# Reading q and v from a PSUM bank in one attention pass, with a new order of work on five engines

**Profile.** One profiled execution on the slowest core, in us unless ns is written; L12 is line 12 of the kernel. 1 busy time (PEld: TensorE's weight loads), 2 busy tenths in 40 slices (PEclk: granted clock), 3 DMA queues, 4 the chain that ended last, 5 costly groups with the idle time before them and its releaser, 6 DMA issues. The chain is left out here.

```text
span 342.9 us, 4282 instructions; the slowest of 8 cores (337.9 to 343.1 us)
## 1 busy us (share of the span) xinstructions
PE 273.0 (80%) x1442; PEld 189.2 (55%) x1442; DVE 271.7 (79%) x402; ACT 182.7 (53%) x418; POOL 224.6 (66%) x135
## 2 busy tenths in 40 slices
PE   2884689789787889398889788969578988879793
PEld 1331334344335466365847566849346887669582
DVE  4537999999979699999964379985548999999543
ACT  2389898989677891572332754023266105443251
POOL 2421458669698994949995898407833840899475
PEclk9987699989999999879999999989969999999898
DMA  5804014222223321011000000000000000000002
GB/s 142 222 1 127 1 31 86 70 60 92 65 86 70 79 66 40 31 45 50 0 0 2 1 2 0 0 2 1 0 2 0 0 2 1 2 0 4 0 0 61
DMA packets 8341, 12.37 MB, mean 36 GB/s; under 512 B 950, under 2 KB 3638, under 8 KB 8192
## 3 DMA queue, kind: packets, MB, share of 16 engines
q1 hardware_dynamic: 8320, 12.11, 13.0%
HBM read 11.52 MB, written 0.59 MB: 35 GB/s over the span
## 5 line engine op out<-in xcount | busy, mean ns | idle before, releaser
L649 POOL TENSOR_TENSOR weighed<-hs,c_sb 128x1024 f32<-128x1024 f32 x32 | 83.3, 2616 | 27.2 <-DVE hs L844 18.3
L1246 PE MATMUL bank<-q_arena,early 128*128 128x128 f32 (+2 forms) x472 | 87.4, 338 | 7.8 <-DVE q_arena L532 2.7
L844 DVE TENSOR_TENSOR_SCAN hs<-d_a,bank 128x1024 f32<-128x1024 f32 x32 | 72.3, 2277 | 5.7 <-ACT d_a L1122 3.0
L1246 PEld LDWEIGHTS bank<-q_arena,early 128*128 128x128 f32 x472 | 64.9, 193 | 20.2 <-issue 4.8
L1246 PE MATMUL bank<-weighed,early 128*128 128x512 f32 x112 | 56.7, 637 | 2.8 <-POOL weighed L649 1.8
L1246 PEld LDWEIGHTS bank<-late,q_arena 128*128 128x128 f32 x388 | 47.5, 196 | 10.5 <-issue 6.1
L1246 PE MATMUL bank<-late,q_arena 128*128 128x128 f32 (+1 forms) x388 | 49.2, 279 | 3.6 <-ACT q_arena L1234 2.1
L1122 ACT ACTIVATE d_a<-q_arena,middle 128x511 f32<-128x511 f32 x64 | 41.8, 710 | 13.1 <-DVE hs L844 13.1
L691 POOL TENSOR_TENSOR q_arena<-q_arena 128x512 f32<-128x512 f32 x25 | 31.7, 1268 | 12.5 <-DVE q_arena L1008 10.1
L1246 PEld LDWEIGHTS bank<-weighed,early 128*128 128x128 f32 x112 | 20.8, 201 | 27.0 <-issue 20.0
L1140 ACT ACTIVATE b_u<-q_arena 128x256 f32<-128x256 f32 x80 | 33.6, 494 | 0.1
(11 more groups left out here) (168 smaller groups left out, 411.8 us busy)
## 6 DMA issues: line engine op xcount, KB each, us to landing
c_sb<-c_rows SPq DMA_DIRECT2D x32, 256.0 KB, 3.3
late<-in_late SPq DMA_DIRECT2D x1, 1061.0 KB
q_xin<-in_x SPq DMA_DIRECT2D x2, 256.0 KB, 6.1
out<-q_xa SPq DMA_DIRECT2D x4, 128.0 KB, 1.9
rows<-in_rows SPq DMA_DIRECT2D x1, 336.0 KB, 10.2
early<-in_early SPq DMA_DIRECT2D x1, 325.0 KB, 4.9
middle<-in_middle SPq DMA_DIRECT2D x1, 273.0 KB, 6.5
conv_in_w<-in_conv_w SPq DMA_DIRECT2D x1, 256.0 KB, 6.8
```

The source lines that it names most:

```text
L649: pool.tensor_tensor(weighed[:, k % 2, :, :], hs[:, k % 2, :, :], c_sb[:, k % C_SLOTS, None, :].broadcast_to([P, HALVES, TOK]), ALU.mult) \
L844: dve.tensor_tensor_scan(hs[:, k % 2, :, :].rearrange("p h t -> p (h t)"), d_a[:, k % 2, :, :].rearrange("p h t -> p (h t)"), input_of(g). ...
L1246: return pe.matmul(out, lhsT, rhs, start=start, stop=stop)
```

**Old kernel.**

| | before |
|---|---|
| time, median of 3 runs | 347.74 us (347.25 to 347.74) |
| the profiled execution | 345.74 us, span 343.1 us on its slowest core |
| busy: TensorE matmuls | 276.1 us (80%) |
| busy: VectorE | 272.3 us (79%) |
| busy: ScalarE | 182.4 us (53%) |
| busy: GpSimd | 224.9 us (66%) |

**Reference program.**

```python
x = x + mamba(_layernorm(x))              # 256 inner channels, 16 states, a scan over 512 tokens
x = x + ffn(_layernorm(x))                # "a": first attention pass
x = x + linear_attention(_layernorm(x))   # "l"
x = x + ffn(_layernorm(x))                # "c": second attention pass, same weights

def ffn(x):
    h = _rmsnorm(x, gamma1)
    q = (h @ Wq + bq).reshape(b, t, H, HD)                       # H = 16 heads of HD = 8
    kv = ((h @ Wdown + bdown) @ Wup + bup).reshape(b, t, H, 2 * HD)
    k, v = jnp.split(kv, 2, axis=-1)
    att = jnp.einsum('bthd,btgd->bthg', q, k) / np.sqrt(HD)      # 16 x 16 heads within a token
    att = jax.nn.softmax(att, axis=-1)
    out = jnp.einsum('bthg,btgd->bthd', att, v).reshape(b, t, D)
    x = x + (out @ Wo + bo)
    h2 = _rmsnorm(x, gamma2)
    gate = jax.nn.softmax(h2 @ Wg + bg, axis=-1)
    return x + jnp.einsum('btd,edf,bte->btf', h2, We, gate)      # 8 experts
```

**Modification.** In stage a0 the scores move to the bank `high`. The bank `low` keeps q for VectorE's products, then takes v, for VectorE's p·v products. The projection of v into `low` now waits for VectorE's q·k products of the pass, and TensorE's sums, in `high`, wait until all four tiles of scores have been read. The waits of the scores for v go where v is in `low`.

```diff
-                self.score_ring = ((self.low,) if b == 0 else ring, ring)
+                self.score_ring = ((self.high,) if b == 0 else ring, ring)
...
-                    multiply_qk(dve, b, s, p, c, s.q if (b, p) == (0, 0) else by_tile(low)).then_inc(s["qk_by_vector"].sem, 1)
+                    multiply_qk(dve, b, s, p, c, by_tile(low)).then_inc(s["qk_by_vector"].sem, 1)
                 if step == "score":
 
                     dve.wait_ge(*qk_made(b, p, c))
-                    dve.wait_ge(*projected(V_COPIED, b, p, "v"))
+                    if s.v_bank[p] != low:
+                        dve.wait_ge(*projected(V_COPIED, b, p, "v"))
...
-                    multiply_pv(dve, b, s, p, c, s.v if (b, p) == (0, 0) else by_tile(s.v_bank[p])).then_inc(s["pv_by_vector"].sem, 1)
+                    multiply_pv(dve, b, s, p, c, by_tile(s.v_bank[p])).then_inc(s["pv_by_vector"].sem, 1)
...
                     if s.v_bank[p] == low:
                         pe.wait_ge(*projected(Q_COPIED, b, p, "q"))
+                        if vector_qk(b, p):
+                            pe.wait_ge(s["qk_by_vector"].sem, vector_qk(b, p))
...
                     pe.wait_ge(*qk_made(b, p, c))
-                    pe.wait_ge(*projected(V_COPIED, b, p, "v"))
+                    if s.v_bank[p] != low:
+                        pe.wait_ge(*projected(V_COPIED, b, p, "v"))
...
+                    if s.sum_bank[p] == high:
+                        pe.wait_ge(s["shifted"].sem, s["shifted"].at(p))
```

All four plans are replaced as well, with a new order throughout. Of GpSimd's plan, the part around a0:

```diff
-m1.u:0 m0.w:10 m0.w:11 m0.w:12 m0.w:13 m0.y:12 m0.w:14 m0.w:15 m1.w:0 m1.w:1 m1.y:0 m1.w:2 m1.w:3 a0.rstd m1.w:4
-m1.w:5 m1.y:4 a0.rstd_ln m1.w:6 m1.w:7 m1.w:8 a0.pv:0 m1.w:9 m1.w:10 m1.w:11 a0.pv:1 a0.pv:2 m1.w:12 m1.w:13 m1.y:12
-m1.w:14 m1.w:15 a0.rstd2 a0.xx1 a0.share:0 a0.share:1 a0.share:2 a0.share:3 a1.rstd a1.rstd_ln a0.share:5 a0.share:7
+m1.u:1 m0.w:9 m0.w:10 m0.w:11 m0.y:10 m0.w:12 m0.w:13 m0.w:14 m0.w:15 m1.w:0 m1.w:1 m1.y:0 m1.w:2 a0.rstd m1.w:3
+m1.w:4 m1.w:5 m1.w:6 a0.rstd_ln a0.qk:0 m1.w:7 m1.w:8 a0.qk:3 m1.w:9 m1.w:10 m1.w:11 a0.pv:0 a0.pv:1 a0.pv:3 m1.w:12
+m1.w:13 m1.w:14 m1.w:15 a0.rstd2 a0.xx1 a0.share:0 a1.rstd a1.rstd_ln a0.share:2 a0.share:3 a0.share:5 a0.share:7
```

More of the change, by code:

```diff
@@ L41 @@
 POOL_PLAN = """
-m0.rstd m0.pick m1.rstd m1.taps:0 m1.taps:1 m0.w:0 m0.w:1 m0.w:2 m0.w:3 m0.w:4 m0.w:5 m0.w:6 m0.w:7 m0.w:8 m0.w:9
-m1.u:0 m0.w:10 m0.w:11 m0.w:12 m0.w:13 m0.y:12 m0.w:14 m0.w:15 m1.w:0 m1.w:1 m1.y:0 m1.w:2 m1.w:3 a0.rstd m1.w:4
-m1.w:5 m1.y:4 a0.rstd_ln m1.w:6 m1.w:7 m1.w:8 a0.pv:0 m1.w:9 m1.w:10 m1.w:11 a0.pv:1 a0.pv:2 m1.w:12 m1.w:13 m1.y:12
-m1.w:14 m1.w:15 a0.rstd2 a0.xx1 a0.share:0 a0.share:1 a0.share:2 a0.share:3 a1.rstd a1.rstd_ln a0.share:5 a0.share:7
-l0.xb l0.rstd a1.qk:2 a1.qk:3 a1.pv:0 a1.pv:2 a1.rstd2 a1.xx1 a1.share:0 a1.share:1 a1.share:2 a1.share:3 a1.share:5
@@ L47 @@
-a1.share:7 l1.xb l1.rstd l0.out_rstd c0.rstd c0.rstd_ln c0.qk:1 c0.qk:2 c0.pv:1 l1.out_rstd c1.rstd c1.rstd_ln c1.qk:2
-c1.qk:3 c0.rstd2 c1.pv:0 c0.xx1 c0.share:0 c1.pv:3 c0.share:1 c0.share:2 c0.share:3 c0.share:4 c0.share:5 c1.rstd2
-c0.share:7 c1.xx1 c1.share:0 c1.share:1 c1.share:2 c1.share:3 c1.share:4 c1.share:7
+m0.rstd m1.rstd m0.pick m1.taps:0 m1.taps:1 m0.w:0 m0.w:1 m0.w:2 m0.w:3 m0.w:4 m0.w:5 m0.y:4 m0.w:6 m0.w:7 m0.w:8
+m1.u:1 m0.w:9 m0.w:10 m0.w:11 m0.y:10 m0.w:12 m0.w:13 m0.w:14 m0.w:15 m1.w:0 m1.w:1 m1.y:0 m1.w:2 a0.rstd m1.w:3
@@ new lines @@
+m1.w:4 m1.w:5 m1.w:6 a0.rstd_ln a0.qk:0 m1.w:7 m1.w:8 a0.qk:3 m1.w:9 m1.w:10 m1.w:11 a0.pv:0 a0.pv:1 a0.pv:3 m1.w:12
+m1.w:13 m1.w:14 m1.w:15 a0.rstd2 a0.xx1 a0.share:0 a1.rstd a1.rstd_ln a0.share:2 a0.share:3 a0.share:5 a0.share:7
+l0.xb l0.rstd a1.qk:2 a1.qk:3 a1.pv:0 a1.pv:2 a1.pv:3 a1.xx1 a1.rstd2 a1.share:0 a1.share:1 a1.share:2 a1.share:5
+a1.share:7 l1.xb l1.rstd l0.out_rstd c0.rstd c0.rstd_ln c0.qk:2 c0.qk:3 c0.pv:0 c0.pv:1 l1.out_rstd c1.rstd c1.rstd_ln
+c1.qk:1 c1.qk:2 c0.rstd2 c1.pv:0 c1.pv:1 c0.xx1 c0.share:0 c0.share:1 c0.share:2 c0.share:3 c1.xx1 c1.rstd2 c0.share:4
@@ L50 @@
+c0.share:5 c0.share:7 c1.share:0 c1.share:1 c1.share:3 c1.share:5 c1.share:7
 """
 VECTOR_PLAN = """
[L52 to L65, removed]
@@ L66 @@
-c1.norm2 c1.logits c1.gate c1.gated:0 c1.gated:1 c1.gated:5 c0.y:0 c1.gated:7 c0.y:1 c1.y:0 c1.y:1
+m0.norm m0.taps m0.weights m1.norm m0.taps1 m0.xc:0 m0.xc:1 m0.rows m0.bc m0.z:0 m0.z:1 m0.bc_low m0.s:0 m0.s:1
+m0.dt:0 m0.dt:1 m0.u:0 m0.u:1 m0.bx:0 m0.scan:0 m0.bx:1 m0.scan:1 m1.xc:0 m0.bx:2 m0.scan:2 m1.xc:1 m0.scan:3 m1.z:0
+m0.scan:4 m0.bx:5 m0.scan:5 m0.rows_low m1.z:1 m0.scan:6 m1.bc m0.scan:7 m0.bx:8 m0.scan:8 m1.s:0 m1.s:1 m0.scan:9
+m1.dt:0 m1.u:0 m1.dt:1 m0.scan:10 m0.bx:11 m0.scan:11 m0.scan:12 m0.scan:13 m0.bx:14 m0.scan:14 m1.bc_low m0.scan:15
@@ new lines @@
+m1.scan:0 m1.bx:1 m1.scan:1 m0.gate m1.scan:2 m1.scan:3 a0.norm m1.bx:4 m1.scan:4 m1.scan:5 m1.scan:6 m1.bx:7
+m1.scan:7 a0.qk:1 m1.scan:8 a0.qk:2 m1.scan:9 m1.bx:10 a0.shift:0 m1.scan:10 a0.score:1 a0.shift:1 m1.scan:11
+a0.score:2 a0.shift:2 a0.score:3 a0.shift:3 m1.scan:12 a0.pv:2 m1.bx:13 m1.scan:13 a0.sum:1 a0.sum:3 a0.total a0.o
+m1.scan:14 m1.scan:15 m1.gate a0.norm2 a0.logits a0.gate a0.gated:0 a1.norm a0.gated:3 a0.gated:4 a0.gated:5
+a0.gated:7 a0.y:0 a0.y:1 l0.norm a1.qk:0 a1.score:0 a1.shift:0 a1.qk:1 a1.score:1 a1.shift:1 a1.shift:2 a1.pv:1
@@ new lines @@
+a1.shift:3 a1.total a1.sum:1 l0.k l0.q a1.sum:3 a1.o l0.k_rstd l0.v a1.norm2 a1.logits a1.gate a1.gated:0 a1.gated:5
+a1.gated:6 l0.kv a1.gated:7 a1.y:0 a1.y:1 l1.norm l0.out l0.xl c0.norm l1.k l1.k_rstd l1.q l1.v c0.qk:0 l1.kv c0.qk:1
+c0.score:0 c0.shift:0 l1.out c0.shift:1 c0.score:3 c0.shift:2 c0.shift:3 c0.pv:2 l1.xl c1.norm c0.pv:3 c0.sum:3
+c0.total c0.o c1.qk:0 c1.qk:3 c1.score:0 c1.shift:0 c1.shift:1 c0.norm2 c1.score:3 c1.shift:2 c1.shift:3 c0.logits
+c1.pv:2 c0.gate c1.pv:3 c1.sum:2 c1.sum:3 c1.total c1.o c1.norm2 c1.logits c1.gate c1.gated:0 c1.gated:1 c1.gated:6
@@ L67 @@
+c0.y:0 c0.y:1 c1.y:0 c1.y:1
 """
 SCALAR_PLAN = """
[L69 to L82, removed]
@@ L83 @@
-c1.gate c1.gated:2 c1.gated:3 c1.gated:4 c1.gated:6
+m0.nrm m0.nT m0.tap m0.rates m0.rows_hi m1.nrm m0.conv:0 m1.nT m0.conv:1 m0.z:0 m1.tap:0 m0.dt_low m0.bc m0.z:1
+m0.abs:0 m0.bc_mid m0.abs:1 m0.exp:0 m0.exp:1 m0.s2:0 m0.s2:1 m1.tap:1 m0.bt m0.decay:0 m0.ut:0 m0.decay:1 m0.decay:2
+m1.conv:0 m1.conv:1 m0.ut:1 m0.bu:3 m0.bu:4 m0.decay:3 m1.z:0 m0.decay:4 m0.rows_mid m0.decay:5 m0.bu:6 m0.bu:7
+m0.decay:6 m1.z:1 m0.bu:9 m0.decay:7 m1.dt_low m1.bc m0.bu:10 m0.decay:8 m1.abs:0 m1.exp:0 m1.abs:1 m1.exp:1
@@ new lines @@
+m0.decay:9 m1.s2:0 m1.s2:1 m0.decay:10 m0.decay:11 m0.bu:12 m0.bu:13 m1.bc_mid m1.bt m1.ut:0 m1.ut:1 m0.decay:12
+m0.decay:13 m0.decay:14 m0.bu:15 m0.decay:15 m1.bu:0 m1.bu:2 m1.decay:0 m1.decay:1 m1.bu:3 m1.decay:2 m1.decay:3
+m1.bu:5 m0.xa m1.decay:4 m1.decay:5 m1.bu:6 a0.scaled m1.decay:6 m1.bu:8 m1.bu:9 m0.gains a0.hT m1.decay:7 a0.lat a0.q
+a0.k m1.decay:8 m1.bu:11 m1.decay:9 m1.decay:10 m1.decay:11 m1.decay:12 a0.nrm a0.prob:0 a0.prob:1 a0.v m1.bu:12
+m1.bu:14 m1.bu:15 a0.prob:2 a0.prob:3 m1.decay:13 m1.decay:14 m1.decay:15 a0.oT a0.x1 a0.squares a0.x1T a0.gate m1.xa
@@ new lines @@
+a0.gated:1 a0.gated:2 a1.scaled a1.nrm a0.gated:6 a1.hT a1.lat a1.q a1.k a1.v l0.nrm l0.nT a1.prob:0 l0.k_exp
+a1.prob:1 a1.prob:2 a1.prob:3 l0.q_exp l0.k_sq a1.oT a1.x1 a1.squares a1.x1T a1.gate a1.gated:1 a1.gated:2 a1.gated:3
+a1.gated:4 l0.kvo l1.nrm l1.nT c0.scaled l1.k_exp l1.q_exp l1.k_sq c0.hT c0.nrm c0.lat c0.q c0.k c0.v l1.kvo c0.prob:0
+c0.prob:1 c0.prob:2 c0.prob:3 c1.scaled c1.nrm c1.hT c1.lat c1.q c1.k c0.oT c0.x1 c1.v c0.squares c0.x1T c1.prob:0
+c1.prob:1 c1.prob:2 c1.prob:3 c0.gate c0.gated:0 c0.gated:1 c0.gated:2 c0.gated:3 c0.gated:4 c0.gated:5 c1.oT
@@ L84 @@
+c0.gated:6 c1.x1 c1.squares c1.x1T c1.gate c0.gated:7 c1.gated:2 c1.gated:3 c1.gated:4 c1.gated:5 c1.gated:7
 """
 TENSOR_PLAN = """
[L86 to L99, removed]
@@ L100 @@
-c1.expert:2 c1.expert:3 c1.expert:4 c1.expert:5 c1.expert:6 c1.expert:7 c1.share:5 c1.share:6
+m0.turn m0.bias:0 m0.xi m0.conv:0 m1.turn m0.z:0 m1.xi:0 m0.xp m0.z:1 m0.dt:0 m0.dt:1 m1.xi:1 m0.b:0 m0.bt m0.ut:0
+m0.ut:1 m0.b:1 m0.skip m0.b:2 m0.y:0 m1.z:0 m0.but:3 m0.but:4 m0.y:1 m0.b:5 m0.y:2 m1.z:1 m0.but:6 m0.y:3 m1.xp
+m0.but:7 m1.dt:0 m1.dt:1 m0.b:8 m0.y:5 m0.but:9 m0.y:6 m0.b:11 m0.y:7 m0.but:10 m0.y:8 m1.bt m1.ut:0 m1.ut:1 m0.y:9
+m0.but:12 m0.but:13 m1.skip m0.b:14 m0.y:11 m0.but:15 m0.y:12 m1.but:0 m0.y:13 m1.b:1 m0.y:14 m0.y:15 m1.but:2
@@ new lines @@
+m1.but:3 m0.out m1.b:4 m1.y:1 m1.y:2 m1.but:5 m1.but:6 a0.turn m1.y:3 m1.y:4 m1.b:7 a0.lat a0.q a0.k m1.but:8 m1.but:9
+m1.y:5 m1.y:6 m1.b:10 a0.score:0 m1.but:11 m1.y:7 m1.y:8 m1.y:9 a0.v m1.b:13 m1.y:10 m1.but:12 m1.y:11 a0.sum:0
+a0.sum:2 m1.but:14 m1.but:15 m1.y:12 m1.y:13 a0.o a0.base1 a0.proj m1.y:14 a0.x1turn m1.y:15 a0.logits a0.expert:0
+m1.out a0.expert:1 a0.expert:2 a0.expert:3 a0.share:1 a0.expert:4 a0.expert:5 a1.turn a0.expert:6 a0.expert:7
```

(8 more changed lines are left out.)

**After the run.** New time over old: 0.9572, so faster.

| | before | after |
|---|---|---|
| time, median of 4 runs | 347.50 us (346.64 to 347.74) | 331.43 us (331.11 to 332.96) |
| ratio | | 0.9572, 95% interval 0.9521 to 0.9622 |
| the profiled execution | 345.74 us, span 343.1 us | 331.16 us, span 329.3 us |
| busy: TensorE matmuls | 276.1 us (80%) | 272.7 us (83%) |
| busy: VectorE | 272.3 us (79%) | 256.6 us (78%) |

The account below looks back on a forecast made before the run. The prediction took VectorE to bound the stage where the second sequence's scan overlaps the first attention pass. It summed 347.74 - 2.6 (this stage) - 1.5 (second pass) = 343.6 us, range 339.5 to 348.0.

Parts of the forecast that it names:

- The step that failed first: Second sequence's scan beside first attention pass: VectorE loses 5.2 us net, half counted, 2.6 us, as GpSimd becomes nearly as full.
- VectorE bounds the stage: Scan beside first attention pass, about 120 to 180 us: VectorE sets the pace, busy 19.09 of 20 us from 140 to 160.
- handing two products to GpSimd pays: Same stage: GpSimd takes two q·k products, 4.52 us each, loses two of three additions of states, and can carry most.
- The other failed step: Late stages: only work VectorE gives away in the second attention pass was counted, 1.5 us; no term for their order.
- this term: Second attention pass: VectorE gives away one p·v product and one score, about 4.6 us; a third counted, 1.5 us.
- The rival: First attention pass: v enters its bank late, GpSimd stands, scan stalls twice, some 4.4 us; about 351 us, chance slower 0.18.

**Why the direction was right and the size wrong.**

The prediction expected 343.6 us, within 339.5 to 348.0; the kernel took 331.43 us. The gain was 16.1 us, four times the 4.1 us forecast.

- **Main cause, about half of the gain: VectorE's products stopped colliding with GpSimd.** In the scan stage, where the second sequence's scan runs beside the first sequence's first attention pass, VectorE's q·k and p·v products had read both operands from SBUF. With nothing but the three operands of VectorE's products read from the SBUF copies again, the changed kernel took 340.36 us, 8.9 us more. With all of the bank change undone, and v projected earlier to that end, it took 340.60 us, so the moved scores and waits by themselves are worth nothing that can be seen. In the run with the three operands put back, a product with both operands in SBUF and a GpSimd operation that reads SBUF ran one behind the other, and the one that began later stood. VectorE's took 2.29 us where it began first, and 3.57 and 4.58 us instead of 2.28 where GpSimd was ahead. GpSimd's work beside each took 2.0 to 2.1 us longer, and the scan, which may not overwrite a buffer before GpSimd has weighed it, waited another 4.7 us. The Trainium skill says so in "SBUF — State Buffer", § Who interferes with whom: a VectorE instruction with two SBUF inputs contends with a GpSimd instruction that reads SBUF, and the later one stands until the first is done. The trace agrees: 1.4 us of GpSimd's product were left when VectorE's began, which grew by 1.3 us, and 2.2 us of VectorE's were left when GpSimd's next operation began, which grew by 2.0 us.

- **The step that failed first: what VectorE saved was halved because GpSimd would be too full, and what the collisions cost GpSimd was put at nothing.** The prediction read that the products took 3.45 and 3.75 us from SBUF and 2.28 us from PSUM, without a reason (these are means of products of 2.47 to 4.43 us, so not a fixed price of SBUF), computed that VectorE would lose 5.2 us net, and counted 2.6 us because GpSimd, with 9.0 us of new products, would become nearly as full. VectorE's work in the stage did fall by 5.4 us on the slowest core, from 73.39 to 68.00 us. GpSimd took 8.2 us for the two products (3.67 and 4.50) and was nearly as full from 140 to 160 us (19.22 us, VectorE 19.60), but this cost almost nothing: the longest wait of a scan for it in the stage was 0.95 us. What made room for the products stood in the rows of before: four GpSimd groups, each some 2 us too long (6.70, 6.72 and 6.74 us for two weighings that take 4.67, and 6.11 for a product of 4.06). Those 8 us went with the collisions, and two additions of states, 4.8 us, went to TensorE, so that GpSimd's busy time in the stage fell from 66.79 to 63.23 us with two more products in it. The stage gained 7.2 us. What it gained beyond VectorE's work is idle time of VectorE, above all one wait of 2.98 us of a scan for ScalarE, whose order is new too; that wait was not tried by itself.

- **That VectorE bounds the stage, and that handing two products to GpSimd pays, was right.** With both products back on VectorE, from PSUM, the kernel took 338.49 us and the scan stage 76.3 instead of 70.5 us, 5.8 us for 4.6 us of work, while GpSimd stood idle for up to 10.2 us at a time. The two parts need each other: reads from PSUM without the new division left the stage at 76.3 us, and the new division with SBUF operands at 78.8 us, against 77.7 us before and 70.5 us with both. What the banks alone give in the old order was not run.

- **The other failed step: the order of the late stages was put at nothing.** The prediction counted 1.5 us for the late stages, a third of the 4.6 us that VectorE gives away in the second attention pass. From the first sequence's norm in that pass to the end the kernel gained 2.0 us (40.3 to 39.0 and 50.5 to 49.8), so this term was nearly right. But the new order and division of the late stages alone, with the code and the banks of before, took 339.75 us instead of 347.31, 7.6 us less. The largest piece is one place in TensorE's order: the second sequence's scan output is projected behind the first expert of the first sequence instead of the fourth, and the second sequence's first attention pass (a1) begins 9.8 instead of 13.2 us after the last scan. With this step alone put back, the changed kernel took 338.26 us, 6.8 us more (5.3 by the stages of the traces), part of which is VectorE standing before the later statistics; so the run shows that the place counts, and the 3.4 us are the difference of the two traces. Of the 7.6 us the stages of the two profiles show 5.1 (3.4, 1.3 and 0.7 gained, 0.3 lost); where the remainder lies is open.

- **The rival did not come.** The prediction's way to a slower kernel was that v, which may enter its bank only after VectorE's q·k products, would hold up GpSimd's p·v products and through them the scan. After the change GpSimd ran them without idle time ahead of them, at 146.43 and 150.45 us.

The middle part (the scan stage) and the late part are nearly independent: each new by itself, they gave ratios of 0.9832 and 0.9778, whose product, 0.961, is close to the 0.957 of both. What the new order ahead of the second sequence's first scan gives was not tried by itself; the rest that it could explain is within the intervals.

**What to carry to other kernels.**

Where VectorE and GpSimd work side by side, look for pairs of rows that are both too long for their shape: here a product of VectorE with two SBUF operands lengthened both, and reading one operand from the PSUM bank in which TensorE had left it took no longer (2.28 us) and freed both engines, at the price that the bank stays taken until the product is made. Count such a collision on both engines, and add the waits of whatever follows the slower one in a fixed order. When a change brings a new order with it, look in the order, not in the counts of work, for the one step that a whole later stage waits for.

**What the runs showed of the hardware.**

- A float32 product of 128x2048 elements on VectorE took 2.28 us with one operand in PSUM, and 2.29 us with both in SBUF where it began ahead of GpSimd: the PSUM operand was no slower. The Trainium skill says in "VectorE: DVE Perf Modes", § Why PSUM operands drop a tier, that a PSUM operand holds fp32 to the single rate. The trace does not contradict it: two SBUF operands were no faster here.
- The scan, with one operand in SBUF and one in PSUM, and the reductions, with one input, kept 2.26 to 2.30 us beside GpSimd's work in every trace, with SBUF operands in the products or without.
